# A new order of all engines' calls and of the late weight loads in a two-layer cross-attention kernel

## What was changed

Lists of calls are reordered on TensorE, ScalarE, VectorE and GpSimd, and two late loads on the queue of SyncE. No call is added or dropped. ScalarE's copy of the scatter matrices gets one more wait, for the first transpose of h, which is written to the same PSUM bank.

```diff
@@ -325,8 +325,8 @@
             load_chunk(8)
             load_chunk(9)
             load_chunk(12)
+            load_chunk(10)
             load_chunk(14)
-            load_chunk(10)
             load_chunk(11)
             load_chunk(13)
             for t in range(NT):
@@ -512,6 +512,7 @@
 
             def scatter_out():
                 act.wait_ge(turned_few_mm, 1)
+                act.wait_ge(ht_mm, 1)
                 copy(scatter[:, :, :], ps[:, H(0), 2 * P:4 * P].rearrange("p (t n) -> p t n", t=NT)).then_inc(scatter_r, 1)
 
             def few_high():
@@ -547,74 +548,74 @@
             fused_v(1)
             squares_g(0)
             split_ft(1)
+            trig_scale(0)
+            squares_g(1)
             squares_f(1)
-            trig_scale(0)
             fill_vblk(0)
-            squares_g(1)
+            trig_scale(1)
+            split_chunk(5)
+            split_chunk(4)
             split_chunk(7)
-            trig_scale(1)
-            split_chunk(4)
             q_out(0)
             fill_vblk(1)
+            residual(0)
+            residual(1)
             q_out(1)
             probs(0, 0, 0)
-            residual(0)
+            split_chunk(6)
             probs(0, 0, 1)
+            probs(1, 0, 0)
             probs_t_out(0, 0, 0)
-            probs(1, 0, 0)
             probs_t_out(0, 0, 1)
             probs(1, 0, 1)
             probs_t_out(1, 0, 0)
+            split_chunk(9)
             probs_t_out(1, 0, 1)
             ctx_t_out(0)
-            split_chunk(5)
             split_chunk(8)
-            residual(1)
+            split_chunk(12)
             ctx_t_out(1)
-            split_chunk(6)
+            split_chunk(10)
+            ck_blocks()
             x2_t_out(0)
-            ck_blocks()
+            squares_x2(0)
             cq_out(0)
-            split_chunk(9)
-            squares_x2(0)
+            x2_t_out(1)
+            split_chunk(14)
+            cq_out(1)
             squares_x2(1)
-            x2_t_out(1)
             probs(0, 1, 0)
-            cq_out(1)
             probs(0, 1, 1)
             probs_t_out(0, 1, 0)
             probs_t_out(0, 1, 1)
             probs(1, 1, 0)
             probs(1, 1, 1)
+            probs_t_out(1, 1, 0)
             cctx_t_out(0)
-            probs_t_out(1, 1, 0)
             probs_t_out(1, 1, 1)
+            split_chunk(11)
+            squares_x3(0)
             mlp_high(0)
-            squares_x3(0)
             cctx_t_out(1)
-            split_chunk(10)
+            split_chunk(13)
             tanh_part(0, 0)
             squares_x3(1)
             tanh_part(0, 1)
             mlp_high(1)
             mlp_high(2)
             tanh_part(0, 2)
-            split_chunk(12)
-            tanh_part(1, 0)
             scatter_out()
             split_h(0, 0)
             split_h(0, 1)
+            tanh_part(1, 0)
             tanh_part(1, 1)
-            split_chunk(11)
             split_h(0, 2)
             tanh_part(1, 2)
             split_h(1, 0)
-            split_chunk(13)
+            split_h(1, 1)
             tanh_part(2, 0)
-            split_h(1, 1)
-            split_chunk(14)
+            split_h(1, 2)
             tanh_part(2, 1)
-            split_h(1, 2)
             split_h(2, 0)
             tanh_part(2, 2)
             split_h(2, 1)
@@ -901,6 +902,7 @@
             highest(0, 1, 1)
             highest(1, 1, 0)
             highest(1, 1, 1)
+            split_left_lo()
             context(0, 1)
             add_cross(0)
             context(1, 1)
@@ -912,23 +914,22 @@
             mlp_low(2)
             few_norm_out()
             mlp(0, 2)
-            mlp(1, 0)
             h_low(0, 0)
             h_low(0, 1)
+            mlp(1, 0)
             mlp(1, 1)
             h_low(0, 2)
             mlp(1, 2)
             h_low(1, 0)
+            h_low(1, 1)
             mlp(2, 0)
-            h_low(1, 1)
-            split_left_lo()
+            h_low(1, 2)
+            add_many(0)
             mlp(2, 1)
-            h_low(1, 2)
             h_low(2, 0)
             mlp(2, 2)
             h_low(2, 1)
             h_low(2, 2)
-            add_many(0)
             few_low()
             add_few(0)
             add_few(1)
@@ -1031,25 +1032,25 @@
             few_tokens()
             root(0, 0)
             root_both(0)
-            gathers()
             root_both(1)
-            split_lo(4)
             root(0, 1)
             split_lo(5)
+            split_lo(4)
+            split_lo(7)
+            gathers()
+            split_lo(9)
+            split_lo(6)
             cross_q_weights()
             root(2, 0)
-            split_lo(7)
+            split_lo(8)
             root(2, 1)
-            split_lo(9)
-            split_lo(6)
-            split_lo(8)
             root(3, 0)
+            split_lo(10)
             mlp_factors(0)
-            split_lo(10)
             root(3, 1)
             mlp_factors(1)
+            split_lo(11)
             split_lo(12)
-            split_lo(11)
             split_lo(13)
             few_factors()
 
@@ -1518,9 +1519,9 @@
             qkv_values(1)
             mask(0)
             scores(0)
+            mask(1)
             keys_t(1)
             queries_t(1)
-            mask(1)
             less_top(0, 0, 0)
             scores(1)
             less_top(0, 0, 1)
@@ -1528,45 +1529,46 @@
             less_top(1, 0, 0)
             probs_t(0, 0, 1)
             less_top(1, 0, 1)
+            probs_t(1, 0, 0)
             values(0, 0, 0)
-            probs_t(1, 0, 0)
             values(0, 0, 1)
+            warm_probs(1, 0)
             probs_t(1, 0, 1)
             values(1, 0, 0)
             context_t(0)
             values(1, 0, 1)
+            warm_probs(1, 0)
             dense(0)
-            warm_probs(1, 0)
-            warm_probs(1, 0)
             context_t(1)
             ctx_kv()
+            dense(1)
             cross_input_t(0)
-            dense(1)
             cross_q(0)
+            cross_input_t(1)
             cross_scores(0)
-            cross_input_t(1)
+            cross_q(1)
             less_top(0, 1, 0)
-            cross_q(1)
+            cross_scores(1)
             less_top(0, 1, 1)
             probs_t(0, 1, 0)
-            cross_scores(1)
+            less_top(1, 1, 0)
             probs_t(0, 1, 1)
+            less_top(1, 1, 1)
             values(0, 1, 0)
-            less_top(1, 1, 0)
             values(0, 1, 1)
-            less_top(1, 1, 1)
-            warm_norm()
             probs_t(1, 1, 0)
             warm_norm()
+            probs_t(1, 1, 1)
             cross_context_t(0)
-            probs_t(1, 1, 1)
+            values(1, 1, 0)
             cross_dense(0)
             warm_probs(0, 1)
-            values(1, 1, 0)
             values(1, 1, 1)
             mlp_input_t(0)
+            scatter_t()
+            warm_norm()
+            warm_norm()
             cross_context_t(1)
-            warm_norm()
             gate_up(0, 0)
             cross_dense(1)
             gate_up(0, 1)
@@ -1574,9 +1576,8 @@
             mlp_input_t(1)
             gate_up(0, 2)
             few_norms()
+            turn_h(0, 0)
             gate_up(1, 0)
-            turn_h(0, 0)
-            scatter_t()
             turn_h(0, 1)
             pe.wait_ge(few_norm_r, 1)
             gate_up(1, 1)
@@ -1584,21 +1585,21 @@
             pe.wait_ge(mit_lo_r, 3)
             gate_up(1, 2)
             turn_h(1, 0)
+            down_units(0, range(0, 3))
+            turn_h(1, 1)
             gate_up(2, 0)
-            turn_h(1, 1)
+            down_units(0, range(3, FULL))
+            turn_h(1, 2)
             bank_read(0, 1)
             gate_up(2, 1)
-            turn_h(1, 2)
+            down_left(0)
             turn_h(2, 0)
             bank_read(0, 2)
             gate_up(2, 2)
-            down_units(0, range(0, 3))
+            down_units(1, range(FULL))
             turn_h(2, 1)
-            down_units(0, range(3, FULL))
-            down_left(0)
+            down_left(1)
             turn_h(2, 2)
-            down_units(1, range(FULL))
-            down_left(1)
             down_units(2, range(0, 4))
             few_scattered(0)
             few_scattered(1)
```

## The program it belongs to

```python
fused = x + sigmoid(concat(x, context) @ W_gate.T + b) * context   # context = softmax(x m^T / 16) m
x = rmsnorm(fused)
h = rmsnorm(x); mixed = where(vm, h @ v_qkv, h @ l_qkv)            # 16 heads of 16, rotary, causal, 64 tokens
x = x + where(vm, ctx @ v_dense, ctx @ l_dense)
ci = rmsnorm(x); x = x + sdpa(ci @ cq_w, ctx_1024 @ ckv_w) @ cdense_w
mi = rmsnorm(x)
v_out = silu(mi @ v_gate) * (mi @ v_up) @ v_down                   # inner width 688
l_out = silu(mi @ l_gate) * (mi @ l_up) @ l_down
out = x + where(vm, v_out, l_out)
```

## Where the time went without the edit

| | us |
|---|---|
| kernel, median of 3 runs | 81.08 (80.77 to 81.37) |
| the profiled execution's own time | 81.25 |
| its span, slowest core | 79.1 (cores 77.9 to 79.1) |
| TensorE busy | 71.9 (91%) |
| ScalarE busy | 50.3 (64%) |
| VectorE busy | 47.0 (59%) |
| GpSimd busy | 33.7 (43%) |

### Profiler output for the unedited kernel

One profiled execution on the slowest core, in us unless ns is written; L12 is line 12 of the kernel. 1 busy time (PEld: TensorE's weight loads), 2 busy tenths in 40 slices (PEclk: granted clock), 3 DMA queues, 4 the chain that ended last, 5 costly groups with the idle time before them and its releaser, 6 DMA issues.

```text
span 79.1 us, 1742 instructions; the slowest of 8 cores (77.9 to 79.1 us)
## 1 busy us (share of the span) xinstructions
PE 71.9 (91%) x621; PEld 59.7 (75%) x621; DVE 47.0 (59%) x135; ACT 50.3 (64%) x123; POOL 33.7 (43%) x44
## 2 busy tenths in 40 slices
PE   3989499999999988999998799998999999999960
PEld 3977287586897857887896458877898897998950
DVE  2004395899949898603597706334567759996260
ACT  6016433729889996795999895739577699641200
POOL 3900002000194385000391599997951929900000
PEclk9999999999999999999999999999999999999999
DMA  0799999920999502400000004887600000000002
GB/s 0 248 205 184 303 317 304 310 81 8 253 222 303 211 12 24 166 0 0 0 0 0 8 0 104 180 285 204 202 11 0 0 0 0 0 8 0 0 34 98
DMA packets 3321, 8.48 MB, mean 107 GB/s; under 512 B 369, under 2 KB 882, under 8 KB 3314
## 3 DMA queue, kind: packets, MB, share of 16 engines
q1 hardware_dynamic: 3314, 8.38, 36.7%
HBM read 8.12 MB, written 0.26 MB: 106 GB/s over the span
## 4 chain that ended last, share of the span: by engine, by line
PE 73%; DMA 9%; ACT 8%; DVE 4%; SPq 1%; issue 1%; DVEq 0%
PE ps L1059 61%; DMA gxf<-in_gxf 9%; PE ps L1300 6%; ACT w_hi L340 4%; PE ps L1438 3%; ACT ckblk L340 2%; DVE top L772 2%; PE ps L1201 1%; ACT ctx_hi L340 1%; DVE kblk L767 1%; ACT sm L468 1%; DVE y L648 1%; PE ps L1356 1%; SPq L311 1%; ACT res L340 0%
## 5 line engine op out<-in xcount | busy, mean ns | idle before, releaser
L943 POOL TENSOR_TENSOR w_lo<-stage,w_hi 128x1024 fp32r<-128x1024 f32 (+2 forms) x9 | 18.8, 2109 | 12.0 <-ACT w_hi L340 12.0
L1059 PE MATMUL ps<-w_lo 128*128 128x256 f32 x33 | 8.9, 383 | 1.4 <-DVE w_lo L651 1.4
L340 ACT ACTIVATE w_hi<-stage 128x1024 fp32r<-128x1024 f32 (+2 forms) x10 | 9.1, 916 | 0.2 <-DMA stage<-in_w_gu 0.2
L1059 PEld LDWEIGHTS ps<-w_lo 128*128 128x128 f32 x33 | 6.4, 248 | 2.2 <-DVE w_lo L651 1.4
L1059 PE MATMUL ps<-w_hi,t_hi 128*128 x18 | 7.5, 416 | 0.0
L772 DVE TENSOR_REDUCE top<-ps 128x8 fp32r<-128x512 f32 x8 | 5.2, 686 | 3.2 <-PE ps L1059 3.2
L947 POOL TENSOR_TENSOR rms<-mean_sq,minus_half 128x1 f32<-128x1 f32 x6 | 3.4, 561 | 8.8 <-ACT sm L355 6.0
L1059 PE MATMUL ps<-w_lo,t_hi 128*128 x18 | 6.7, 371 | 0.0
L1059 PE MATMUL ps<-qkv_hi,t_hi 128*128 128x512 f32 (+1 forms) x16 | 5.7, 357 | 0.0
L340 ACT ACTIVATE sm<-ps 128x512 f32<-128x512 f32 x8 | 4.7, 599 | 1.4 <-PE ps L1300 1.4
L1059 PE MATMUL ps<-qkv_lo,t_hi 128*128 128x512 f32 (+1 forms) x16 | 5.4, 338 | 0.0
(11 more groups left out here) (215 smaller groups left out, 193.0 us busy)
## 6 DMA issues: line engine op xcount, KB each, us to landing
stage<-in_w_gu SPq DMA_DIRECT2D x4, 512.0 KB, 7.3
stage<-in_w_qkv SPq DMA_DIRECT2D x4, 384.0 KB, 8.9
stage<-in_w_down SPq DMA_DIRECT2D x2, 512.0 KB, 4.8
stage<-in_w_gu SPq DMA_DIRECT2D x2, 352.0 KB, 4.0
stage<-in_w_dense SPq DMA_DIRECT2D x1, 512.0 KB, 11.0
xw<-in_xw SPq DMA_DIRECT2D x1, 384.0 KB, 4.3
w_late<-in_w_late SPq DMA_DIRECT2D x1, 384.0 KB, 7.4
gxf<-in_gxf SPq DMA_DIRECT2D x1, 314.0 KB, 7.1
```

The costliest lines, as they stand in the source:

```text
L340: return act.activation(out_, in_, ACT.Copy, scale=scale)
L943: pool.tensor_tensor(lo, raw(n), f32(hi), ALU.subtract).then_inc(w_lo_r[n % RING], 1)
L1059: return pe.matmul(o, lhs, rhs, start=start, stop=stop, skip_group_check=True)
```

## A guess before measuring

The prediction took TensorE to bound the kernel, the gain being what ScalarE's queue costs it before the MLP. Terms 0.85 - 0.15 - 0.7 - 0.2 = -0.2 us gave 80.9 us, range 79.8 to 82.0.

## On the chip

About level: a run takes 0.36% more time than it did.

| | before | after |
|---|---|---|
| median, us | 80.90 (22 runs) | 81.17 (22 runs) |
| ratio, 95% interval | | 1.0036 (1.0019 to 1.0054) |
| profiled execution: own time, span | 81.25, 79.1 | 81.16, 79.0 |
| TensorE, ScalarE busy in it | 71.9, 50.3 | 73.3, 50.7 |

A forecast was written before the change was run, and what follows sets the result against it.

The forecast's parts named there:

- The opening of the attention: Before the first query copy ScalarE makes three weight splits instead of two; +0.85 us on scores and probabilities.
- a wait of 0.2: In the attention's opening, ScalarE's wait of about 0.2 us on the rotary factor goes, as tile 1's squares come earlier.
- Dense and cross attention up to the cross scores: The chain runs through ScalarE's splits; a narrower split and a residual gone, a square sum added: -0.15 us.
- a narrower split: In dense and cross attention, the last of ScalarE's splits is 704 columns wide and takes 0.25 us less.
- The cross attention: Chunk 9's split leaves, chunk 14's comes in, tile 1's cross scores run earlier; most TensorE idle time returns: -0.7 us.
- Fewer collisions: A further gain of about 0.2 us, taken beside looser scheduling of GpSimd's lower parts.
- an MLP whose order feeds no idle slot: The MLP's calls are the same and TensorE has next to no gap there; only the MLP's start counts.
- looser timing of GpSimd's lower parts: GpSimd's first split of 1024 columns starts ten microseconds earlier; about 0.2 us was taken for fewer collisions.

## Review

### Why the prediction was wrong

The prediction gave 80.9 us, 0.2 us less than the 81.08 then known for the kernel before; in the common runs the change is 0.29 us slower. The time of 81.17 us lies inside the range of 79.8 to 82.0, and the outcome is within 1%, but the sign is wrong.

**The main cause.** The change moves ScalarE's weight splits forward, out of the MLP, where TensorE is full and ScalarE holds up nothing for long. One of them lands where TensorE waits for ScalarE: in front of the first query copy there are now three splits instead of two, and TensorE starts the first scores 0.68 us later. A split is 0.95 us of the chain of waits; the new order of the square sums beside it gives 0.27 us back. With the order of ScalarE's opening put back and that third split given to GpSimd, the scores started 0.68 us earlier and the kernel ended 0.68 us earlier, at 0.9949 (0.9914 to 0.9984) of the kernel before. With that old order and all three splits on ScalarE the scores and the end both came 0.95 us later than so, at 1.0069 (1.0039 to 1.0099). With the third split only moved, behind the second query copy on the same engine and ahead of the first exponential, the scores came 0.64 us earlier, but the first context transpose was no earlier and the time stayed at 1.0034 (1.0007 to 1.0060) of the kernel before. So the loss is ScalarE's added split ahead of the first exponential. Between the exponentials the change puts two further splits, of 1.06 and 0.82 us, and takes a residual of 0.51 us out; that stretch got only 0.14 us longer, as ScalarE's idle time in it went down from 1.71 to 0.82 us. Behind the self attention the change loses 0.59 us and wins 0.70 up to the MLP, and the MLP's gain of 0.38 us doesn't pay for the rest: with the attention's new order alone and the MLP's lists as before the kernel took 1.0081 (1.0052 to 1.0109).

**The opening of the attention, forecast at +0.85 us for one more split of 1.05 us, less a wait of 0.2: right in its mechanism.** It measured +0.68 at the first scores, where a split counts 0.95 us and the order gives 0.27 back, and +0.82 at the first context transpose. That the second number comes so near to 0.85 is in part luck: 0.14 of it arises between the scores and the context transpose, where two more splits stand between the exponentials, for which the forecast had no term. A part of the order was read wrong without harm: the value blocks of tile 0 now stand behind a square sum more and the key transposes come 0.29 us later, which I hadn't seen; but putting only this order back, with all three splits kept, made the kernel slower, 1.0069 (1.0039 to 1.0099), since ScalarE then waits again (0.16 us) for a root from GpSimd.

**Dense and cross attention up to the cross scores, forecast at -0.15 us: this is the step that failed.** It measured +0.59 us (6.42 us from the first context transpose to the cross scores before, 7.01 after). The term took 0.25 us for a narrower split and 0.4 for a residual off ScalarE's work and added 0.5 for a square sum. It counted ScalarE's splits and copies in the stretch, as if the sum of its work were the length of the chain, and didn't ask where TensorE's product sits between two of these copies. Before, ScalarE copied the first input, then made the key blocks (1.46 us) while TensorE made the query product. Now TensorE transposes that input only behind the second dense product, ScalarE copies it behind the key blocks, and the product's 0.72 us are a link of their own. From the first context transpose to the end of the last split in the stretch the chain did get shorter, by 0.38 us; from there to the cross scores it got longer, from 1.97 to 2.93 us. The square sum cost nothing, as it ran beside the product, and ScalarE waited another 0.41 us for the product behind it. This is read from the two chains. With the input's transposes and its copy alone put back in their old places the kernel took 1.0063 (1.0024 to 1.0102), as another call in the new list then waits 0.71 us for VectorE, so no run shows what this order by itself is worth.

**The cross attention, forecast at -0.7 us, most of TensorE's idle time there: right.** From the cross scores to the first MLP input transpose it went from 9.55 to 8.94 us, and 0.09 us less followed up to the first gate and up product, -0.70 in sum. TensorE's idle time from 44 to 55 us fell by 0.56 of that, from 0.85 to 0.29 us.

**Fewer collisions, -0.2 us, and an MLP whose order feeds no idle slot: too small.** The MLP gave -0.38 us. Two transposes of the scatter matrices leave it for a slot in which TensorE waited: moved alone in the kernel before, they brought 0.9962 (0.9934 to 0.9991), 0.20 us at the last down product. The diff shows this move, and the forecast had no term for it; it said that the MLP's calls stayed the same. The other 0.17 us come with the early splits; the chain shows that of the last chunk on VectorE, for which the last transposes of h had waited. The forecast's own reason, looser timing of GpSimd's lower parts, isn't shown by any run.

The sum as measured, at the last down product: 0.82 + 0.59 - 0.70 - 0.38 = +0.33 us, against the forecast's 0.85 - 0.15 - 0.7 - 0.2 = -0.2. The dense and cross term alone is off by 0.74 us, more than the whole gap of 0.53; the MLP's made up for 0.18 of it.

The Trainium skill says in "PSUM — Partial Sum Buffer", Engine vs sequencer instructions, that ScalarE's, VectorE's and GpSimd's queues are strict first in, first out. The trace of the kernel after agrees: the first query copy, whose transposes TensorE had finished more than a microsecond before, started at 27.99 us, directly behind the third split.

### What to carry to other kernels

Work that is only due later, such as a weight split, isn't free because its engine shows an average of 64% busy: look at the place where it goes. Where the queue has no idle time and the bounding engine waits for it, the work's whole length can reach the end, as 0.95 us did here ahead of the first exponential, and moving it a few calls along that queue bought nothing. Where the queue waits between its calls, as between the exponentials, splits of 1.06 and 0.82 us went in and the stretch grew by only 0.14 us. Put late work into such gaps, give it to an engine that waits in that stretch, or leave it in the stage that another engine bounds. When calls swap on two engines, follow the ping-pong between them, as the sum of one engine's work misses a product that was hidden under a copy and now stands between two. And in a stage that TensorE fills, small transposes moved out to a slot where it waits can be worth their own length: two of them, 0.22 us in the chain, brought 0.20.

### What the runs showed of the hardware

GpSimd's copy of a 128x1024 float32 chunk to fp32r in SBUF took 1.03 us, no longer than ScalarE's 1.04 to 1.05 us for the same split, while its subtraction on the same shape took 2.35 us. In the chain of waits one such split on ScalarE counts 0.95 us, as the next operation starts 0.95 us after it.

VectorE's subtraction of the last chunk (64x512) took 1.15 us in the MLP of the kernel before, where GpSimd was busy throughout, first with a subtraction of its own, and 0.69 us in the cross attention of the kernel after, where GpSimd was idle. The kernel before with only the scatter matrices' transposes moved has 1.15 us, and all five variants with the new attention lists have 0.69. No run changed GpSimd's work alone, so that GpSimd is the cause isn't shown.

The whole comparison stands at a granted clock of 0.994 to 1.000 on every core of the profiled executions, so the clock is no part of the difference.
